# A gated cross-attention block with a quantised MLP: token scale in the operands, conv taps from PSUM, maxima by pairs

### What does this kernel compute?

```python
def act_quant(x):
    scale = 127.0 / jnp.clip(jnp.max(jnp.abs(x), axis=-1, keepdims=True), 1e-05)
    return jnp.clip(jnp.round(x * scale), -128, 127) / scale
def weight_quant(w):
    scale = 1.0 / jnp.clip(jnp.mean(jnp.abs(w)), 1e-05)
    return jnp.clip(jnp.round(w * scale), -1, 1) / scale
def bit_linear(x, w):
    return jnp.einsum('bsd,hd->bsh', act_quant(x), weight_quant(w))
x = x + jnp.tanh(g_xattn[0]) * cross_attention(_layernorm(x), ctx_1024, ctx_1024, Wq, bq, Wk, bk, Wv, bv, Wo)   # 16 heads of 64
h = bit_linear(_layernorm(x), w1)            # 512 -> 2048
h = silu(depthwise_conv1d(h, conv_w, conv_b))  # 3 taps along the tokens
x = x + jnp.tanh(g_ffn[0]) * bit_linear(h, w2)  # 2048 -> 512
```

### Which lines change?

The scale of each token (`up_gain`) is multiplied into the quantised tile before it is turned. The product is no longer a whole number that bf16 holds, so the turned tile is split into a high and a low fp32r part, and the first MLP matmul runs over both, with `w1q` in fp32r. Its PSUM result is then the hidden chunk itself, in five banks. ScalarE reads it for the centre tap and the bias, VectorE for the left and the right tap; `hidden`, `left_tap`, `CONV_PLAN` and GpSimd's part are gone. Silu runs on pairs of chunks. The maxima take two routes: pairs 1, 3 and 5 are turned by TensorE and reduced together; of pairs 0, 2, 4 and 6 ScalarE takes magnitudes, and VectorE folds them into one tile, `largest`, which is turned once at the end; the last two chunks are turned and reduced singly. GpSimd gives the inverse deviation of tiles 2 and 3 after three pieces of w2 instead of eight and eleven, and ScalarE rounds the rest of w2 among the chunks.

```diff
--- before.py
+++ after.py
@@ -134,17 +134,13 @@
 CONTEXT_SPLIT_AT = {4 * p + 6: p for p in range(NP - 1)}
-W2_BEFORE_TILE = {2: range(0, 8), 3: range(8, 11)}
-W2_LATE = 14
...
+W2_EARLY = 3
+UP_BANKS = 5
+CONV_BUFS = 6
+RIGHT_LATER = 1
+TURNED_PAIRS, FOLDED_PAIRS = (1, 3, 5), (0, 2, 4, 6)
 LAST_CHUNKS = 4
...
@@ -188,18 +184,15 @@
         turned = banks[:, 4:6].rearrange("p q (c k) -> p q c k", c=TC)
         proj, head_out = banks[:, 6], banks[:, 7]
         token_acc = [banks[:, b] for b in (6, 0, 1, 2)]
-        up_acc, misc, up_spread_acc = banks[:, 4:6], banks[:, 7], banks[:, 3]
-        max_acc = [banks[:, b] for b in range(MAX_BANKS)]
+        misc = banks[:, 7]
+        turned_tile = [banks[:, b] for b in (7, 3)]
+        up_acc = [banks[:, b] for b in (4, 5, 0, 1, 6)]
+        pair_acc = banks[:, 2:4]
         x_sb = sb("x_sb", [P, TC, D], F32)
-        cH, cL = sb("cH", [P, NP, S], F32R), sb("cL", [P, NP, S], F32R)
-        acts = sb("acts", [P, 4, DC, S], F32R)
...
+        w1q = sb("w1q", [P, DC, F], F32R)
...
-        with ExitStack() as attention:
+        with ExitStack() as until_wo, ExitStack() as attention:
+            cH, cL = sb("cH", [P, NP, S], F32R, until_wo), sb("cL", [P, NP, S], F32R, until_wo)
+            acts = sb("acts", [P, 4, DC, S], F32R, until_wo)
...
         with ExitStack() as mlp:
+            act_q = sb("act_q", [P, FC, S], BF16, mlp)
+            conv, sizes = sb("conv", [P, CONV_BUFS, S], F32, mlp), sb("sizes", [P, 2, S], F32, mlp)
+            largest, down_quant = sb("largest", [P, S], F32, mlp), sb("down_quant", [P, S], F32, mlp)
+            until_here = FC * S // 2 + (CONV_BUFS + 4) * S
+            sb("beside_wo", [P, 2 * NP * S + 4 * DC * S - until_here], F32, mlp)
             act_out = sb("act_out", [P, FC, S], F32, mlp)
-            act_q = sb("act_q", [P, FC, S], BF16, mlp)
-            hidden = sb("hidden", [P, HIDDEN_BUFS, S + 2], F32, mlp)
...
+            xn, xg = sb("xn", [P, 2, D], F32, mlp), sb("xg", [P, 2, D], F32, mlp)
+            xgH, xgL = sb("xgH", [P, DC, S], F32R, mlp), sb("xgL", [P, DC, S], F32R, mlp)
+            w2q = sb("w2q", [P, FC, D], BF16, mlp)
+            chunk_max = sb("chunk_max", [P, TC, 6], F32, mlp)
+            down_diag_sb = sb("down_diag_sb", [P, TC, P], F32, mlp)
...
@@ -466,30 +455,11 @@
             wait_apart(pool, w2_mean, 1)
             for t in range(2):
                 inverse_deviation(t)
-            for t in (2, 3):
-                scale_w2(W2_BEFORE_TILE[t])
+            scale_w2(range(W2_EARLY))
+            for t in range(2, TC):
                 inverse_deviation(t)
-            scale_w2(range(W2_BEFORE_TILE[3][-1] + 1, FC))
-            def add_taps(f):
...
+            scale_w2(range(W2_EARLY, FC))
...
-            def copy_xqT(t):
-                wait_apart(act, up_gain_done, t + 1)
...
+            def xg_high_part(t):
+                act.wait_ge(xg_turned, t + 1)
+                act.copy(xgH[:, :, t * P:(t + 1) * P], turned_tile[t % 2].rearrange("p (c q) -> p c q", c=DC)).then_inc(xg_high, 1)
+            round_w2(range(W2_EARLY))
+            for t in range(TC):
+                xg_high_part(t)
             act.activation(silu_warm[:], minus_half[:, 0:1], ACT.Silu)
-            def tap_products(f):
-                plan = CONV_PLAN[f]
...
+            def center_tap(f):
+                act.wait_ge(up_done, f + 1)
                 wait(act, act_done, f + 1 - CONV_BUFS)
-                act.activation(conv[:, f % CONV_BUFS], hidden[:, f % HIDDEN_BUFS, 1:S + 1], ACT.Identity, bias=conv_bias[:, f:f + 1],
-                               scale=taps[:, f, 1:2]).then_inc(products_done, 1)
...
+                act.activation(conv[:, f % CONV_BUFS], up_acc[f % UP_BANKS], ACT.Identity, bias=conv_bias[:, f:f + 1],
+                               scale=taps[:, f, 1:2]).then_inc(center_done, 1)
+            def silu(f, n):
+                act.wait_ge(conv_done, f + n)
+                act.wait_ge(w2_ready, f + n)
+                i = f % CONV_BUFS
+                act.activation(act_out[:, f:f + n], conv[:, i:i + n], ACT.Silu).then_inc(act_done, n)
+            def size(pair):
+                act.wait_ge(act_done, 2 * pair + 2)
+                wait(act, folded, 2 * FOLDED_PAIRS.index(pair))
+                act.activation(sizes[:], act_out[:, 2 * pair:2 * pair + 2], ACT.Abs).then_inc(sized, 1)
             for f in range(FC):
-                if f >= SILU_LATER:
-                    silu(f - SILU_LATER)
...
+                center_tap(f)
+                if f + W2_EARLY < FC:
+                    round_w2((f + W2_EARLY,))
+                if f % 2 == 1 and f > 1:
+                    silu(f - 3, 2)
+                    if f // 2 - 1 in FOLDED_PAIRS:
+                        size(f // 2 - 1)
+            silu(FC - 2, 1)
+            silu(FC - 1, 1)
             act.wait_ge(down_spread, 1)
             act.copy(down_quant[:], misc).then_inc(down_quant_done, 1)
@@ -838,63 +800,87 @@
...
                 for t in tiles:
-                    dve.tensor_scalar(up_gain[:, col[t]], up_step[:, col[t]], w_mean[:, 0:1], None, ALU.mult).then_inc(up_gain_done, 1)
+                    tile_chain[t % 2].step(dve.tensor_scalar(up_gain[:, col[t]], up_step[:, col[t]], w_mean[:, 0:1], None, ALU.mult))
                 for t in tiles:
                     tile_chain[t % 2].before(apart=True)
                     tile_chain[t % 2].step(dve.tensor_scalar(xn[:, t % 2], xn[:, t % 2], up_inv[:, col[t]], ROUND, ALU.mult, ALU.add))
                 for t in tiles:
                     tile_chain[t % 2].before()
-                    dve.tensor_scalar(xq[:, t], xn[:, t % 2], ROUND, None, ALU.subtract).then_inc(xq_done, 1)
-                dve.wait_ge(xq_done, tiles[-1] + 1)
+                    wait(dve, xg_turned, t - 1)
+                    dve.tensor_scalar(xg[:, t % 2], xn[:, t % 2], ROUND, up_gain[:, col[t]], ALU.subtract, ALU.mult).then_inc(xg_done, 1)
+                dve.wait_ge(xg_done, tiles[-1] + 1)
+            def xg_low_part(t):
+                cols = slice(t * P, (t + 1) * P)
+                dve.wait_ge(xg_high, t + 1)
+                dve.tensor_tensor(xgL[:, :, cols], turned_tile[t % 2].rearrange("p (c q) -> p c q", c=DC), xgH[:, :, cols].bitcast(F32),
+                                  ALU.subtract).then_inc(xg_low, 1)
...
-            for tiles in ((0, 1), (2, 3)):
-                for t in tiles:
...
+            for t in (0, 1):
+                add_attention((t,))
+            quantise((0, 1))
+            for t in (2, 3):
+                add_attention((t,))
+                xg_low_part(t - 2)
+            quantise((2, 3))
+            for t in (2, 3):
+                xg_low_part(t)
+            def add_left_tap(f):
+                dve.wait_ge(center_done, f + 1)
+                tile = conv[:, f % CONV_BUFS, 1:S]
+                dve.scalar_tensor_tensor(tile, up_acc[f % UP_BANKS][:, 0:S - 1], taps[:, f, 0:1], tile, ALU.mult, ALU.add).then_inc(left_added, 1)
+            def add_right_tap(f):
                 dve.wait_ge(left_added, f + 1)
-                for j in {"N": (2,), "H": (1,), "G": (1, 2)}[plan]:
-                    ins = dve.scalar_tensor_tensor(conv[:, f % CONV_BUFS], hidden[:, f % HIDDEN_BUFS, j:S + j], taps[:, f, j:j + 1], conv[:, f % CONV_BUFS],
-                                                   ALU.mult, ALU.add)
...
-                ins.then_inc(conv_done, 1)
-            def largest(f):
-                dve.wait_ge(max_turned, f + 1)
-                dve.tensor_reduce(chunk_max[:, :, f], max_acc[f % MAX_BANKS].rearrange("p (t k) -> p t k", t=TC), AX_X, ALU.max,
+                tile = conv[:, f % CONV_BUFS, 0:S - 1]
+                dve.scalar_tensor_tensor(tile, up_acc[f % UP_BANKS][:, 1:S], taps[:, f, 2:3], tile, ALU.mult, ALU.add).then_inc(conv_done, 1)
+            def fold_sizes(pair):
+                n = FOLDED_PAIRS.index(pair)
+                dve.wait_ge(sized, n + 1)
+                if n == 0:
+                    dve.tensor_tensor(largest[:], sizes[:, 0], sizes[:, 1], ALU.max).then_inc(folded, 2)
+                for i in range(2) if n else ():
+                    dve.wait_ge(folded, 2 * n + i)
+                    dve.tensor_tensor(largest[:], largest[:], sizes[:, i], ALU.max).then_inc(folded, 1)
+            def largest_of_pair(pair):
+                n = TURNED_PAIRS.index(pair)
+                dve.wait_ge(pair_turned, n + 1)
+                dve.tensor_reduce(chunk_max[:, :, n], pair_acc.rearrange("p f (t k) -> p t f k", t=TC), AX_XY, ALU.max,
                                   apply_absolute_value=True).then_inc(max_read, 1)
-            for f in range(FC):
-                scale_hidden(f)
...
+            def largest_of(turned, bank, col):
+                dve.wait_ge(turned, 1)
+                dve.tensor_reduce(chunk_max[:, :, col], bank.rearrange("p (t k) -> p t k", t=TC), AX_X, ALU.max,
+                                  apply_absolute_value=True).then_inc(max_read, 1)
```

(155 more changed lines are left out.)

36 lines of the change are left out of this document (removed).

### What does the profiler show before the change?

How to read it: one execution, slowest core, us unless ns; L and a number is a source line. 1 busy time by engine, 2 the same in 40 slices (tenths; PEclk the granted TensorE clock), 3 DMA queues, 4 the chain that set the end, 5 groups by cost and what they waited for, 6 DMA issues and landing times.

```text
span 323.1 us, 4119 instructions; the slowest of 8 cores (319.5 to 323.1 us)
## 1 busy us (share of the span) xinstructions
PE 274.9 (85%) x1284; PEld 190.8 (59%) x1284; DVE 234.1 (72%) x387; ACT 199.4 (62%) x421; POOL 165.5 (51%) x183
## 2 busy tenths in 40 slices
PE   8499979999989999999999979969973778642695
PEld 8486657677667677777776755656852234332132
DVE  1945375767667758886986996883875699997993
ACT  1553796888896776986877893552187498730000
POOL 0663343416437228467346459581485588844900
PEclk9789999999999999999999996979995797965879
DMA  7954333523451301454443534300880000000003
GB/s 179 296 146 114 103 98 94 128 68 99 130 152 58 87 31 57 141 180 139 138 132 97 145 117 113 116 3 0 236 286 0 0 0 0 3 0 0 0 0 130
DMA packets 15349, 30.82 MB, mean 95 GB/s; under 512 B 1888, under 2 KB 2016, under 8 KB 14816
## 3 DMA queue, kind: packets, MB, share of 16 engines
q1 hardware_dynamic: 15328, 30.56, 32.3%
HBM read 27.41 MB, written 1.05 MB: 88 GB/s over the span
## 4 chain that ended last, share of the span: by engine, by line
PE 59%; DVE 18%; DMA 8%; issue 6%; POOL 4%; ACT 3%; SPq 1%; DVEq 0%; POOLq 0%; ACTq 0%
PE banks L951 12%; PE banks L943 8%; PE banks L1011 8%; PE banks L1002 7%; PE banks L1001 6%; PE banks L1022 5%; DMA act_out<-in_w 4%; PE banks L1023 4%; PE banks L1129 4%; DVE conv L875 3%; DVE chunk_max L884 3%; DMA x_sb<-in_x 2%; DVE hidden L868 2%; PE banks L970 2%; DVE act_out L906 2%
## 5 line engine op out<-in xcount | busy, mean ns | idle before, releaser
L431 POOL TENSOR_SCALAR probs<-probs,inv_sum 128x512 f32<-128x512 f32 x64 | 43.6, 694 | 83.1 <-DVE inv_sum L744 83.1
L555 ACT ACTIVATE probs<-banks,neg_max 128x512 f32<-128x512 f32 x64 | 43.7, 689 | 12.7 <-DVE neg_max L739 12.3
L749 DVE TENSOR_TENSOR ptL<-banks,ptH 128x512 fp32r<-128x512 f32 x64 | 41.3, 684 | 10.6 <-ACT ptH L563 10.5
L739 DVE TENSOR_REDUCE neg_max<-banks 128x2 f32<-128x1024 f32 x32 | 39.0, 1218 | 3.2 <-PE banks L1002 2.8
L563 ACT CAST ptH<-banks 128x512 fp32r<-128x512 f32 x64 | 34.7, 593 | 5.4 <-PE banks L1011 5.0
L1011 PE MATMUL banks<-consts,probs 128*128 128x128 f32 x256 | 35.2, 282 | 3.1 <-DVE ptL L749 2.4
L1011 PEld LDWEIGHTS banks<-consts,probs 128*128 128x128 f32 x256 | 30.4, 145 | 8.0 <-POOL probs L431 3.4
L1002 PE MATMUL banks<-kL,qHL 64*128 64x512 f32 x64 | 32.4, 506 | 0.0
L1022 PE MATMUL banks<-ptH,vHL 128*128 128x512 f32 x64 | 26.8, 418 | 6.5 <-issue 3.9
L1001 PE MATMUL banks<-kHH,qHL 128*128 128x512 f32 x64 | 31.1, 486 | 0.0
L1023 PE MATMUL banks<-ptL,vHL 128*128 128x512 f32 x64 | 25.6, 400 | 0.0
(11 more groups left out here) (128 smaller groups left out, 621.6 us busy)
## 6 DMA issues: line engine op xcount, KB each, us to landing
prep<-in_w SPq DMA_DIRECT2D x48, 256.0 KB, 3.5
act_out<-in_w SPq DMA_DIRECT2D x4, 1024.0 KB, 12.2
stage<-in_wk SPq DMA_DIRECT2D x8, 256.0 KB, 3.0
stage<-in_wq SPq DMA_DIRECT2D x8, 256.0 KB, 3.3
stage<-in_wv SPq DMA_DIRECT2D x8, 256.0 KB, 4.0
kHH<-kHH SPq DMA_DIRECT2D x16, 128.0 KB, 2.5
stage<-in_wo SPq DMA_DIRECT2D x8, 256.0 KB, 3.8
x_sb<-in_x SPq DMA_DIRECT2D x2, 512.0 KB, 6.2
```

The costliest lines, as they stand in the source:

```text
L431: pool.tensor_scalar(tile, tile, inv_sum[:, u % 2, q:q + 1], 1.0, ALU.mult, ALU.mult).then_inc(probs_done, 1)
L555: act.activation(probs[:, u % 2, q], scores[:, u % 2, q], ACT.Exp, bias=neg_max[:, u % 2, q:q + 1], accum_out=row_sum[:, u % 2, q:q + 1]). ...
L739: dve.tensor_reduce(neg_max[:, u % 2], scores[:, u % 2], AX_X, ALU.max, negate=True).then_inc(max_done, 1)
L749: dve.tensor_tensor(pt_tile(ptL, u, q), turned[:, q], pt_tile(ptH, u, q).bitcast(F32), ALU.subtract).then_inc(pt_low, 1)
```

### How long did it take before?

| | |
|---|---|
| measured time, median of 3 runs | 324.81 us (324.0 to 325.15) |
| profiled execution, span of the slowest core | 323.1 us |
| span of the other cores | 319.5 to 322.9 us |
| TensorE busy (share of the span) | 274.9 us (85%) |
| VectorE | 234.1 us (72%) |
| ScalarE | 199.4 us (62%) |
| GpSimd | 165.5 us (51%) |
| mean granted TensorE clock, slowest core | 0.919 |

### What did the forecast say?

TensorE's 128 matmuls and turns, about 35 us, were to bound the stage with VectorE running behind; first matmul +2 us, last maximum +3.4 us, taken as +2.7 us, nothing changed after: 327.5 us, between 323.0 and 331.0 us.

### Faster or slower?

Change in run time: +2.1%.

The changed kernel takes 331.52 us (median of 4 runs, 330.5 to 332.35) against 324.65 us before (median of 4 runs): 6.9 us more, a ratio of 1.0211 (95% interval 1.0171 to 1.0251). The profiled execution has a span of 329.9 us on its slowest core, against 323.1 us.

A forecast was written before the change was run, and what follows sets the result against it.

The forecast's parts named there:

- TensorE's doubled work: First MLP matmul: TensorE runs 128 matmuls instead of 64, and VectorE runs behind it; 0.65 chance of slower.
- the tail behind TensorE's last matmul: After the first MLP product: last right tap near 291.5 us, then silu, fold, three turns, three reductions; last maximum near 295 us.
- the later start: Before the first MLP matmul: VectorE waits for the turn and high part of tile 0; first matmul at 251.6 us, +2 us.
- 0.7 us taken off for catching up: At the last maximum: VectorE may catch up a little, so +2.7 us was taken instead of +3.4 us.
- behind the maximum: Rest of the kernel after the last maximum: nothing changes.
- TensorE's length: First MLP product: twelve matmuls in 4.79 us, others about 0.225 us each, 24 turns at about 0.15 us; about 35 us.
- the earlier inverse deviation: Before the first MLP matmul: earlier rstd gives back 1.1 us, which goes into longer fp32 turns and last low parts.
- The turned pairs: MLP loop: VectorE asks for pair 1 at chunk 7, TensorE turns it only after chunk 9; VectorE then runs behind.
- VectorE's saving: Stage around the first MLP matmul: VectorE's work falls to 31 us against about 40.

### Why was the prediction right in its direction and too small in its size?

The forecast was 2.7 us slower, 327.5 us, with 331.0 us as the upper bound; measured were 331.52 us, 6.9 us slower. It was forecast that TensorE's doubled work fills the stage and makes the kernel slower, and that held; the terms around it did not. The steps that failed are the tail behind TensorE's last matmul (8.5 us forecast, 10.9 us measured), the later start (2.0 us against 2.9 us as the mean of eight cores) and 0.7 us taken off for catching up, of which nothing came.

On the slowest cores, core 1 before and core 4 after, the forecast has the first matmul at 251.6 us, about 35 us of TensorE, and the maximum over all chunks near 295 us. Measured were 253.83 us, 34.7 us and 299.40 us. The 4.2 us that are missing in the forecast are then +2.2 us at the first matmul, -0.3 us of TensorE, +2.4 us of tail, +0.7 us of allowance, and -1.0 us behind the maximum, to rounding. Of the 2.2 us, 1.8 us are no step of the forecast: another core is the slowest one after, and it ends its output projection at 240.85 us, where core 1 had done so at 239.04 us.

**Main cause.** The first MLP matmul now runs over a high and a low part, 128 matmuls instead of 64, and TensorE becomes the pace of the stage: on the slowest core it is the whole chain of waits from 253.83 to 284.81 us. With the low part's matmuls left out, all else as changed, the time is that of the kernel before (ratio 1.0017, 0.9980 to 1.0053), where the changed kernel has 1.0211; the stage from the first matmul to the maximum over all chunks falls from 44.9 to 40.5 us, and it was 40.8 us before the change. With ScalarE relieved of 13 roundings but all 128 matmuls kept, the stage stays at 44.2 us.

**TensorE's length was right, partly by luck.** Forecast were about 35 us from the first matmul to the last; 34.0 us were measured as the mean of eight cores, 34.7 us on the slowest. The sum had 4.8 us for twelve matmuls at the low clock, 0.225 us for each other one and 24 turns at 0.15 us, 3.6 us; no run shows an fp32 turn of 0.15 us, only 0.11 us at full clock and 0.236 us at the low one. On the slowest core 16 matmuls started 0.42 us apart, 6.8 us in all, the others 0.233 us, and only 16 turns, of 0.11 us each, stood before the last matmul, 1.8 us. What was too little and what was too much about cancelled. That part of the matmuls ran at the lower clock was in the sum: on the slowest core after, the granted clock was 0.50 from 250 to 260 us, after TensorE had stood idle, and 1.00 from 260 us on. The Trainium skill, page "TensorE: Matmul & The Clock Gate", section "What's actually happening", says that "the default state is throttled, and activity releases the throttle"; the trace agrees, with 0.50 behind the pause and 1.00 after steady work.

**The start was under-rated.** Forecast was that the first matmul comes 2 us later, all of it by VectorE's wait for the turned tile 0, while the earlier inverse deviation (`rstd`) pays for the longer turns and the low parts. Measured from the end of the output projection it came 2.9 us later (12.96 against 10.04 us). With the low parts of tiles 0 and 1 taken after both tiles are added, so that VectorE doesn't wait there, 1.1 us came back (11.84 us). The other 1.8 us stayed. The chain of waits of the slowest core shows a part of them: eight fp32 turns in a row took 1.98 us at the low clock, and a high part of 0.59 us and a low part of 0.70 us follow before TensorE may begin, where the kernel before had two times a turn of 0.60 us with a bf16 copy of 0.60 us behind: 3.4 us from the first of these turns to the first matmul instead of 2.6 us. Also both normalisations now stand after the fourth tile's statistics, where before one was done while VectorE waited. This split of the 1.8 us is read from the rows and was not tried by itself.

**The tail was under-rated.** Forecast were 8.5 us from the last matmul to the maximum over all chunks (286.5 to 295 us): 5.0 us until VectorE has added the last right tap, and 3.5 us behind it. It took 10.9 us, on each core within 0.01 us. Both parts were mis-sized. VectorE had a little more left over: on the slowest core it worked almost without a break from 284.83 us, and had added the last right tap at 294.4 us, 5.9 us after TensorE's last matmul at 288.54 us. The rest took 5.0 us: the last fold ended at 295.77 us, TensorE had stood idle for 6 us by then, its granted clock was back at 0.50, and twelve turns took 2.83 us, 0.236 us each. At full clock eight had taken 0.87 us, so twelve would take 1.3 us; the low clock in this place is 1.5 us of the 2.4 us that were missing, an estimate from these rows.

**The turned pairs were the wrong reason for it.** Forecast was that VectorE falls behind because it asks for each turned pair two chunks before TensorE turns it. It does wait for them, 2.2 us as the mean of eight cores. With the pairs asked for two chunks later these waits were gone, but the stage became longer by 0.8 us (45.7 us), since VectorE then waited 7.8 us instead of 4.7 us for ScalarE's centre tap, which is queued behind silu and the magnitudes. The two engines wait for each other in turn; removing one of the waits only shows the other.

**The allowance for catching up was wrong.** The sum of terms was +3.4 us at the maximum over all chunks, and 0.7 us was taken off because VectorE may catch up. It never did; on core 4 that maximum came 8.0 us later than on the same core before (299.40 against 291.44 us). What was gained is elsewhere: behind the maximum the kernel is 0.8 us shorter as the mean of eight cores, which the forecast had at zero. The work there is the same; the last 48 matmuls took 12.2 us on the slowest core before (granted clock 0.86 in them) and 11.3 us on five of the eight cores after (granted clock 1.00). No edit of the change is aimed at that.

**Where VectorE's saving went.** Forecast was a shorter VectorE list, 31 us against about 40. On core 4 its busy time in the stage fell from 37.05 to 31.73 us, so the saving is real, if smaller. It bought nothing: with only the high part multiplied the stage was 40.5 us, as before the change (40.8), and 39.7 us with ScalarE relieved as well. There VectorE still spans 36.6 us from its first tap to the reduction over all chunks, with 5.0 us of waits in it; the rest of the stage is the time until the first chunk and its centre tap are there, 2.9 us. On the slowest core after, the first fold starts only at 271.18 us, behind the left taps of six chunks, so VectorE waits early, for chunks, and is behind late.

**What made the old taps long.** Before the change, a tap on VectorE that read two tiles of SBUF while GpSimd added two tiles took up to 1.83 us. The two last taps of each core before, with the same operands and GpSimd idle, took 0.75 us, and the 32 taps after, which read PSUM while GpSimd is quiet, 0.74 us. So GpSimd's adds made them long, and not the place that they read. The Trainium skill, page "SBUF — State Buffer", section "SBUF: two separate sides", calls the ports that VectorE and GpSimd share "an exclusive lock, not a bandwidth split", for a VectorE instruction with two SBUF inputs against a GpSimd one that reads SBUF. The trace agrees for the adds; ten taps that lay beside a GpSimd multiply of one tile alone took 0.74 to 0.75 us.

**The same load elsewhere costs less.** The kernel before with each of its 64 matmuls issued twice had a stage of 42.5 us, 1.6 us longer than its own, and a ratio of 1.0041 (1.0007 to 1.0074). VectorE stayed the pace there: from its first tap to the maximum it took 35.4 us with 0.7 us of waits, 36.1 us with the matmuls issued once. Only the start grew, from 4.8 to 7.1 us between the first matmul and VectorE's first tap. A loop limited by VectorE had room on TensorE for most of the 14 us; the changed loop, whose VectorE list is 5 us shorter, had not.

### To carry to other kernels

Folding a scale into an operand saves a pass on one engine, but if the product needs two parts the matmul work doubles: add the new load to the engine that had room, and look whether it becomes the pace. When an engine is taken off the critical path, count what follows the other engine's last piece of work by itself, at the clock that it will have after its idle time. Removing a visible wait between two engines that feed each other can gain nothing: here the wait moved to the next thing in the queue.

### What did the runs show of the hardware beside this?

- Turns of 128x128 fp32 took 0.11 us each in a row at full clock and 0.236 us at a granted clock of 0.50.
- Steady fp32r matmuls of 512 columns started 0.233 us apart at full clock.
- From the maximum over all chunks to the last matmul of the kernel the cores took either 28.2, 27.3 or 26.4 us, steps of 0.9 us, in kernels whose work there is the same. Two rows of matmuls make the steps: the eight that spread the scale took 2.08 or 1.16 us, and the last 48 took 12.2 or 11.3 us. Core 6 after has both long ones (28.2 us in all, granted clock 0.79 from 315 to 320 us), core 7 both short ones (26.4 us, clock 1.00 from 310 to 320 us).
